# Attention weighted two quads behind its scores, with a diagonal's queries spread over the column groups

**Trace summary.** The page is one execution under the profiler, slowest core; times in us unless marked ns, Lnnn a source line. Parts: engine busy times, 40 slices in busy tenths (PEclk is TensorE's granted clock), DMA queues, the critical chain, the costliest instruction groups (busy, mean ns, idle before and its releaser), DMA issues. The chain is left out here.

```text
span 842.7 us, 19213 instructions
## 1 busy us (share of the span) xinstructions
PE 791.3 (94%) x7242; PEld 480.7 (57%) x7243; DVE 556.1 (66%) x1072; ACT 512.9 (61%) x756; POOL 304.2 (36%) x226
## 2 busy tenths in 40 slices
PE   5899999999999999999998798989999999999994
PEld 2366333333333333333332486778888888877883
DVE  4575789999999999999980397973333333222395
ACT  4441687777887877778879587335444444453543
POOL 5050594555434355554541012132333333301121
PEclk9999999999999999999999999999999999999997
DMA  9783244234444433334332498373432222321372
GB/s 300 129 220 139 113 152 127 91 112 138 139 151 152 151 115 109 112 130 141 114 114 113 164 422 196 128 247 59 77 76 75 76 75 76 75 58 50 96 201 75
DMA packets 68360, 111.44 MB, mean 132 GB/s; under 512 B 39485, under 2 KB 49918, under 8 KB 63934
## 3 DMA queue, kind: packets, MB, share of 16 engines
q1 hardware_dynamic: 63134, 93.36, 36.5%
q0 software_dynamic: 4816, 16.65, 5.7%
q10 hardware_dynamic: 336, 0.40, 0.4%
HBM read 66.60 MB, written 32.37 MB: 117 GB/s over the span
## 5 line engine op out<-in xcount | busy, mean ns | idle before, releaser
L169 DVE TENSOR_REDUCE partial<-ring 128x1 f32<-128x512 f32 (+3 forms) x509 | 308.8, 669 | 30.0 <-PE ring L151 21.1
L692 ACT ACTIVATE probs<-scores 128x1024 f32<-128x1024 f32 (+1 forms) x320 | 270.9, 904 | 63.1 <-PE scores L739 32.6
L755 PE MATMUL acc<-probs,values 128*32 128x512 f32 (+3 forms) x1280 | 170.1, 541 | 0.9 <-ACT acc_sb L697 0.7
L1263 ACT ACTIVATE hid<-turned 128x512 f32<-128x512 f32 (+1 forms) x112 | 65.5, 584 | 161.3 <-PE turned L1424 127.7
L1664 DVE TENSOR_TENSOR work<-hid,work 128x512 f16<-128x512 f32 (+1 forms) x112 | 76.8, 690 | 124.9 <-ACT work L1268 100.3
L1449 PE MATMUL ops<-weights,work 128*128 (+1 forms) x1320 | 149.1, 273 | 2.7 <-issue 2.1
L151 PE MATMUL ring<-kstack,qstack 48*128 48x512 f16 (+1 forms) x580 | 143.8, 350 | 2.1
L1424 PE MATMUL turned<-mats,weights 128*128 128x256 f16 (+1 forms) x1344 | 144.0, 262 | 1.9 <-DMA mats<-attn 1.1
L1449 PEld LDWEIGHTS ops<-weights,work 128*128 128x128 f16 x1320 | 128.2, 98 | 19.3 <-issue 3.9
L667 POOL TENSOR_TENSOR a_w_in<-a_w_in,w_scale 128x2304 f32<-128x2304 f32 x16 | 64.4, 4027 | 206.4 <-DMA a_w_in<-w_all 206.4
L1424 PEld LDWEIGHTS turned<-mats,weights 128*128 (+1 forms) x1344 | 122.3, 98 | 20.5 <-issue 3.5
(11 more groups left out here) (203 smaller groups left out, 702.2 us busy)
## 6 DMA issues: line engine op xcount, KB each, us to landing
a_w_in<-w_all SPq DMA_DIRECT2D x16, 1152.0 KB, 8.0
w_split_d<-a_w_out SPq DMA_DIRECT2D x16, 1152.0 KB, 5.7
weights<-w_split_d SPq DMA_DIRECT2D x6, 2048.0 KB, 19.7
weights<-w_split_d POOLq DMA_DIRECT2D x3, 2048.0 KB
qstack<-q_split SPq DMA_DIRECT2D x72, 64.0 KB, 2.6
kstack<-k_split SPq DMA_DIRECT2D x72, 64.0 KB, 2.8
weights<-by_token SPq DMA_DIRECT2D x8, 512.0 KB, 8.3
attn<-xT SPq DMA_DIRECT2D x4, 512.0 KB, 7.5
```

What stands on the lines that cost most here:

```text
L169: return nc.vector.tensor_reduce(out=found[:, places[0]:places[-1] + 1:step], in_=bank[:, 0:WIDTH[n]].rearrange("p (k w) -> p k w", k=len( ...
L692: nc.scalar.activation(probs[:, s % 2, at:at + w], scores[half][:, first:first + w], ACT.Exp, scale=QK_SCALE).then_inc(exp_done, 1)
L755: mm = nc.tensor.matmul(acc[VW * j:VW * (j + 1), QB - w:QB], values[:, h, k0 + j], probs[:, s % 2, at:at + w], start=first, stop=last)
L1263: nc.scalar.activation(h32, hps[b].rearrange("p (j n) -> p j n", n=TW)[:, :, 0:w], ACT.Silu, scale=1.0 / WSCALE).then_inc(silu_done, 1)
```

**Starting point.**

| what | value |
| --- | --- |
| median of three runs | 844.12 us (843.93 to 846.46) |
| the profiled execution's own time, and its span | 844.39 us, 842.7 us |
| TensorE busy | 791.3 us (94%) |
| VectorE busy | 556.1 us (66%) |
| ScalarE busy | 512.9 us (61%) |
| exponentials, first and last start | 90.1 us, 468.6 us |

**Computes.**

```python
scores = jnp.einsum('bhqd,bhkd->bhqk', q, k) / jnp.sqrt(jnp.float32(Dh))
causal = jnp.tril(jnp.ones((S, S), dtype=bool))
scores = jnp.where(causal[None, None], scores, jnp.float32(-jnp.inf))
attn = jax.nn.softmax(scores, axis=-1)
out = jnp.einsum('bhqk,bhkd->bhqd', attn, v)
```

**Patch.** A quad is weighted two quads behind its scores instead of one, with three buffers of probabilities instead of two, and the copies of `acc` move one quad later with it. In the diagonal quads of the second to fourth query block each column group gets 320 queries: group 0 gives 192 of its 512 to group 3, which has 128 of its own, and group 1 gives 64 of its 384 to group 2, which has 256. That makes six matmuls where there were four. The diagonal of the first query block keeps its four.

```diff
+LAG = 2
+NPROBS = LAG + 1
-        probs = sb("probs", [P, 2, TPQ * QB], f32)
+        probs = sb("probs", [P, NPROBS, TPQ * QB], f32)
+        def weighings(s):
+            qb, k0 = QUADS[s]
+            own, given_away = [], []
+            for j, at, w in sorted((j, half * 2 * QB + at, w) for half in range(2) for j, at, w in halves_of(s)[half]):
+                more = w - (QB + P) // 2 if k0 == qb * TPQ and qb > 0 else 0
+                if more > 0:
+                    given_away.insert(0, (TPQ - 1 - j, j, at, QB - w, more))
+                    at, w = at + more, w - more
+                own.append((j, j, at, QB - w, w))
+            return own + given_away
...
-                    if half == 0 and quad >= 2:
-                        act.wait_ge(pv_done, quad - 1)
+                    if half == 0 and quad >= NPROBS:
+                        act.wait_ge(pv_done, quad - NPROBS + 1)
-                    nc.scalar.activation(probs[:, s % 2, at:at + w], scores[half][:, first:first + w],
+                    nc.scalar.activation(probs[:, quad % NPROBS, at:at + w], scores[half][:, first:first + w],
...
-                    if s == 0 and h > 0:
+                    if s == LAG - 1 and h > 0:
                         copy_acc(h - 1, NQ - 1)
                     for qb in range(NQ - 1):
-                        if s == LAST_QUAD[qb] + 1:
+                        if s == LAST_QUAD[qb] + LAG:
                             copy_acc(h, qb)
...
-                for j, at, w in sorted((j, half * 2 * QB + at, w) for half in range(2) for j, at, w in halves_of(s)[half]):
-                    mm = nc.tensor.matmul(acc[VW * j:VW * (j + 1), QB - w:QB], values[:, h, k0 + j],
-                                          probs[:, s % 2, at:at + w], start=first, stop=last)
+                parts = weighings(s)
+                for n, (group, j, at, first_query, w) in enumerate(parts):
+                    mm = nc.tensor.matmul(acc[VW * group:VW * (group + 1), first_query:first_query + w], values[:, h, k0 + j],
+                                          probs[:, quad % NPROBS, at:at + w], start=first,
+                                          stop=last and group not in [x[0] for x in parts[n + 1:]])
...
-                    if h * NQUAD + s > 0:
-                        weigh(*divmod(h * NQUAD + s - 1, NQUAD))
+                    if h * NQUAD + s >= LAG:
+                        weigh(*divmod(h * NQUAD + s - LAG, NQUAD))
                     through_ring(RING[h][s][2])
-            weigh(H - 1, NQUAD - 1)
+            for s in range(NQUAD - LAG, NQUAD):
+                weigh(H - 1, s)
```

More of the change, by code:

```diff
@@ L745, in weigh @@
                 qb, k0 = QUADS[s]
-                pe.wait_ge(exp_done, 2 * (h * NQUAD + s) + 2)
+                quad = h * NQUAD + s
+                pe.wait_ge(exp_done, 2 * quad + 2)
                 first, last = k0 == 0, s == LAST_QUAD[qb]
```

**Forecast.** TensorE was taken to bound the attention, VectorE close behind. Of at most 15 us from 48 shorter diagonals 60%, about 9 us, would arrive, the lag adding next to nothing: 835.5 us, range 829 to 843.

**Outcome.** The kernel needs nearly the same time, 0.41% less.

The changed kernel takes 840.58 us (median of 14 runs, 838.24 to 842.19), the kernel before 844.31 us beside it (842.98 to 846.77): a ratio of 0.9959, 95% interval 0.9947 to 0.9970. It is 3.7 us faster; 8.6 us were forecast.

The account below looks back on a forecast made before the run.

Parts of the forecast that it names:

- a spread diagonal takes 0.72 us instead of 1.04: Attention's diagonal quads: at 320 queries per column group the weighting takes about 0.72 us, 0.32 less than 1.04.
- The fear that the two added matmuls would run only after the first four: Diagonal weighting: added matmuls start late, 1.22 us each, 48 bring 853 us; chance of slower by over 0.3%: 0.09.
- about 60% of 15 us arrives: Attention: 48 shorter diagonals save 15 us at most; since TensorE sometimes waits for VectorE, 60% arrives, about 9 us.
- VectorE's average wait for the ring: Attention: VectorE waits 14.1 us over 250 us for pieces in the ring, about 1.3 us a head for TensorE.
- the lag gives next to nothing itself: Attention: weighting two quads behind gives next to nothing itself; one more weighting is left at the end, under 1 us.
- the weightings had nothing to gain: Attention: the scores' second half already waits for the same exponential, so the weighting has nothing left to wait for.

**Why the prediction had the direction right and the size wrong.**

**The main cause.** The change takes 0.87 us of TensorE's time out of every head (three weightings at 0.75 us instead of 1.04), and a steady head (from the zeroing of `acc` to the next head's) became only 0.26 us shorter, 23.87 us after 24.13. TensorE does not set the pace of a whole head: in some quads it waits for VectorE, in others for ScalarE, and there a short weighting only makes the wait longer (for ScalarE from 0.30 to 0.59 us where this could be compared). With VectorE's reductions halved in both kernels (they leave out half of the columns) the same change gave 0.60 us a head, so VectorE, through the ring of three PSUM banks from which it reduces, holds back 0.34 us. Weighting two quads behind the scores costs another 0.14 us, measured in a kernel with the longer lag and the old diagonals. Nearly all of the remaining 0.13 us is lost from quad 1 to quad 2, where even with halved reductions only 0.17 of 0.29 us arrived; a wait of 0.16 us for ScalarE's exponentials stands there, which the kernel before with halved reductions does not show:

```profile
252.29 0.10 PEld L747 LDWEIGHTS scores<-qstack,kstack 49*128 49x128 f16 x2 [0.16 <-ACT probs L709]
```

**That a spread diagonal takes 0.72 us instead of 1.04: nearly right.** It took 0.75 us, a saving of 0.29 us instead of 0.32. The fear that the two added matmuls would run only after the first four, for 1.22 us in all, did not come true: twelve instructions ended in 0.75 us, one of 320 columns alone being 445 ns. The Trainium skill, "TensorEngine Tiling (Array Packing)", section Key Properties, says that different tiles can execute their loads and matmuls in parallel. The trace agrees, 0.75 us for 12 instructions whose own durations add up to 4.2 us.

**That about 60% of 15 us arrives, 9 us: this is the step that failed.** A steady head gained 0.26 of the 0.87 us, 30%, which over 16 heads would be 4.2 us; the run gained 3.7. The share of 60% was taken without a working of its own, beside VectorE's average wait for the ring, 1.3 us a head. That average says that VectorE has room somewhere, not in which quads. In the changed kernel the short weightings stand behind quads 1, 4 and 7. Against the kernel with the longer lag and the old diagonals the saving arrived whole behind quad 4 (0.30 us), behind quad 7 0.11 us of it, behind quad 1 none: there VectorE reduces seven pieces without a gap, before and after the change, and TensorE waits for it before it can form the next piece. VectorE's timeline in the kernel before, then in the changed one, and the wait of TensorE's weight load in the changed one:

```profile
260.81 4.14 DVE L169 TENSOR_REDUCE partial<-ring 128x1 f32<-128x512 f32 x7 [0.29 <-PE ring L151]
```

```profile
260.61 4.14 DVE L172 TENSOR_REDUCE partial<-ring 128x1 f32<-128x512 f32 x7 [0.31 <-PE ring L154]
```

```profile
263.01 0.09 PEld L154 LDWEIGHTS ring<-kstack,qstack 48*128 48x128 f16 x1 [0.32 <-DVE partial L172]
```

With halved reductions the distance from quad 1 to quad 2 did fall, from 2.23 to 2.06 us, and that from quad 7 to quad 8 by the whole 0.32 us.

**That the lag gives next to nothing itself: it costs.** The longer lag with the old diagonals is slower than the kernel before, 847.8 us against 844.9, a ratio of 1.0040 (1.0018 to 1.0062). It was right that the weightings had nothing to gain: the waits from 150 to 400 us have none of a weighting for an exponential, before or after. What was missed is the copy of `acc`, which the lag puts ahead of the exponentials of quad 3, behind a wait of 0.43 us for the weighting of quad 0. The distance from quad 3 to quad 4 grows from 1.97 to 2.12 us. That the copy is the reason is read from the timelines; no run moved it alone.

**What the prediction left out: ScalarE.** With the spread and the old lag of one quad the short weightings stand behind quads 0, 3 and 6, and only the first gave time back (1.95 to 1.71 us). Behind quads 3 and 6 the distance stays at 1.97 us even with halved reductions, TensorE's wait for the exponentials grows from 0.30 to 0.59 us, and two exponentials of a full quad take 1.94 us there. The lag moves the short weightings out of two quads that ScalarE holds, into one that VectorE holds, one that it holds in part and one that is free. The gain and the lag's own cost cancel: a head takes 23.86 us with the spread alone and 23.87 with both, and the times, 841.56 and 840.58 us, come from separate sets of runs whose intervals overlap.

**Left open.** In the profiled runs the first head of the changed kernel is 1.8 us longer than before (26.15 after 24.34), during a low clock of TensorE. With the longer lag alone it took 24.84 us, with the spread alone 23.98; which part is the lag and which the clock was not separated. The clock goes with the time: of the 14 runs of the changed kernel the five with a mean granted clock of 0.985 or 0.986 took 838.24 to 840.51 us, the six with 0.979 to 0.981 took 841.41 to 842.19 us. Nor is it settled how much of the small difference of 2.4 us in time between the two kernels with halved reductions is due to the clock.

**What to carry to other kernels.**

Take a mark that recurs in every turn of a loop, here the weighting, and list the distances between marks. A distance hardly longer than the work of another engine (here 1.97 us beside 1.94 us of exponentials) is a sign that it will not shrink when TensorE does less, as it did not here; the average wait of an engine (1.3 us a head) did not tell that. Before moving work by a turn, follow every operation that moves with it, and ask what it then stands ahead of in its own engine's list.

**What the hardware showed beyond that.**

TensorE's granted clock at the start of the attention differs between kernels that do nearly the same work. Stretches of 5 us from 85 to 105 us: busy time by engine (PE, PEld, DVE, ACT, POOL), then the granted clock, in the kernel before and then in the changed one:

```profile
85.00:90.00 5.00, 3.79 (x33) 2.28 (x31) 2.47 (x5) 1.80 (x2) 0.00 (x0) 1.00 0.13 20
90.00:95.00 5.00, 4.15 (x32) 1.42 (x33) 3.43 (x6) 3.83 (x6) 1.04 (x1) 0.69 0.92 369
95.00:100.00 5.00, 5.00 (x45) 1.59 (x45) 4.60 (x9) 4.19 (x6) 4.94 (x2) 0.97 0.21 86
100.00:105.00 5.00, 4.97 (x56) 1.83 (x48) 4.72 (x9) 4.01 (x6) 4.92 (x3) 1.00 0.00 0
```

```profile
85.00:90.00 5.00, 3.32 (x30) 1.86 (x29) 2.65 (x5) 2.26 (x3) 0.00 (x0) 1.00 0.20 29
90.00:95.00 5.00, 4.62 (x36) 1.80 (x36) 4.49 (x9) 4.07 (x6) 1.15 (x1) 0.63 0.96 393
95.00:100.00 5.00, 5.00 (x23) 0.92 (x21) 2.25 (x4) 2.56 (x3) 4.94 (x2) 0.50 0.13 53
100.00:105.00 5.00, 4.98 (x54) 2.16 (x52) 4.35 (x8) 3.62 (x5) 4.92 (x3) 0.85 0.00 0
```

TensorE was partly idle from 85 to 90 us in both (3.79 and 3.32 us busy of 5). Then the clock fell to its lower level, 1.2 of 2.4 GHz: in the changed kernel for parts of 90 to 95 and 100 to 105 us and all through 95 to 100 us, in the kernel before for part of 90 to 95 us and hardly beyond (0.97). A full quad's weighting took 1.93 us in that time:

```profile
97.81 1.93 PE L774 MATMUL acc<-probs,values 128*32 128x512 f32 x8
```

With halved reductions TensorE was busy for 3.21 us from 85 to 90 us in all three kernels; with the spread alone and with the kernel before the clock then stayed at 1.00, with the whole change it fell to 0.58, 0.50 and 0.90 in the three stretches. That was no chance of one execution: over the whole span the mean granted clock was 0.975 to 0.980 in all four runs of the changed kernel with halved reductions and 0.987 to 0.990 in all four of the kernel before with them. What decides it stays open.

The column groups run on without each other. In the diagonal weighting of the kernel before that begins at 259.19 us, the instructions that had started by 259.35 us are (count; minimum, median and maximum ns; starts; shapes):

```profile
L755 PE MATMUL acc<-probs,values x5: 273/403/617, 259.2 to 259.3; 128*32 128x128 f32 x2, 128*32 128x512 f32 x1, 128*32 128x384 f32 x1, 128*32 128x256 f32 x1
```

The second instruction of the last group (128 columns) has started while the second of the first group (512) has not. The Trainium skill, "TensorE: Matmul & The Clock Gate", section "The mechanism" of Part 3, says that matmuls start and end strictly in program order. By these starts they do not, across column groups: of the second instructions, that of the group given last starts first here. The added matmuls of the changed kernel run in among the others too: in the diagonal that begins at 260.94 us, the first instruction of the 192 added queries starts at 261.20 us, the second ones of groups 0 and 1 at 261.23 and 261.24 us.
